# First loads, layer norms ahead of parameters, heads by halves, and four buffers for the weight composition in a decoder layer

## The chip, the cores and the metric

One Trainium2 chip, one of its cores. The metric is the device time of one execution in microseconds (us); the kernel is built for eight sequences of 512 positions and 256 features. A core has five engines with an instruction stream each: TensorE (PE in the rows; its weight loads are PEld), VectorE (DVE), ScalarE (ACT), GpSimd (POOL) and SyncE (SP). They meet through semaphores. DMAs are issued here from SP's queue and, in the composition, from ScalarE's queue as well (SPq and ACTq in the rows).

## The reference

A pre-norm decoder layer: differential attention with cosine logits, cross attention to a context, and a feed-forward layer whose two weight matrices are composed from chosen low-rank primitives.

```python
def compose_weight(logits, A, B):           # 64 primitives of rank 64, 32 are taken
    vals, idx = jax.lax.top_k(logits, 32)
    w = jax.nn.softmax(vals)
    return jnp.einsum('k,kir,kro->io', w, A[idx], B[idx])

def self_attention(x):                      # x: (8, 512, 256), layer norm already applied
    q, k, v = x @ Wq.T, x @ Wk.T, x @ Wv.T  # 8 heads; q and k each in two parts of 16
    scale = 15 * sigmoid(raw) * (1 + 0.5 * tanh(head_delta - head_delta.mean()))
    L1, L2 = l2norm(q1) @ l2norm(k1).T * scale, l2norm(q2) @ l2norm(k2).T * scale
    G = tanh(delta_gain * (L1 - L2))
    lam = exp(sum(lambda_q1 * lambda_k1)) - exp(sum(lambda_q2 * lambda_k2)) + 0.5
    y = (softmax(L1 + G) - lam * softmax(L2 - G)) @ v
    y = y * rsqrt(mean(y * y) + 1e-5) * subln_weight * 0.5
    return y @ Wo.T + bo

x = x + self_attention(layernorm(x))
x = x + cross_attention(layernorm(x), ctx)  # 16 heads of 16, masked softmax
W1 = compose_weight(fc1_logits, fc1_A, fc1_B)   # A: (64, 256, 64), B: (64, 64, 1024)
W2 = compose_weight(fc2_logits, fc2_A, fc2_B)   # A: (64, 1024, 64), B: (64, 64, 256)
return x + gelu(layernorm(x) @ W1) @ W2
```

## The kernel before

The kernel runs in five stages on one core: set-up, self attention, cross attention, composition of W1 and W2, and the feed-forward layer. Everything is written out by hand: each engine's stream stands in one function, in the order in which it is to run, and every dependence is a semaphore. `link` makes an instruction of VectorE or GpSimd wait for the one before it.

**Loads.** SP issues nine loads of constants and weights (self weights `ws`, `cst`, `scalars`, `sub`, `bo_all`, cross weights `wx`, `lr`, `lc`, `io`; L335 to L337), all on one semaphore, `s_const`, and then the eight sequences `xs[:, b]` on `s_x` (L341). TensorE and VectorE wait for all nine, VectorE later for all of x (L1637).

**Parameters and choice.** VectorE negates part of the query weights, scales `sub` (L1358 to L1361), and then works out the scales and lambda from `scalars` (L1363 to L1382), with ScalarE for tanh and exp (L935 to L940). Then comes the choice of primitives (L1619 to L1635, TensorE's part L638 to L646): ranks by comparison, weights into `pw`, indices into `idx`. After that `statistics(0)`, `normalise(0)` and `statistics(1)` start the layer norms of the first two sequences; GpSimd works out the deviations (`deviations`). GpSimd has meanwhile set several tiles by memset, among them three rows of `kx` (L1135), which lies in the tile `heads`.

**Heads.** The list `ahead` holds the projections of the first sequence: transposes of the normalised x, q and k (evacuated to `raw`), their squares, the sums of squares (`ss`), v. SP takes the sums through DRAM (`spread_norms`), GpSimd makes inverse norms of them (`inverse_norms`, 13 steps), SP spreads these into `sq`, and GpSimd's `parts` scales four tiles j of `raw` and splits each into two 16-bit parts (j = 0, 1 are q, j = 2, 3 are k; c = j % 2 is the half of the heads). `spread_heads` waits for all four, writes the parts to DRAM in ten DMAs, waits for these, and reads them back in eight as `heads`, in the layout that the score matmuls want. Only then can TensorE begin the scores (`difference` L595). `second` holds the same projections for the second sequence; its q and k are evacuated into `raw` once `parts` has released it.

**Attention loops.** `self_sequence` runs a sequence in 32 tiles (8 heads by 4 key blocks), with the projections of later sequences in between; heads of sequence b + 1 are spread while sequence b is at work, in one of two halves of the tile. The cross attention runs in a like manner.

**Composition.** 32 primitives are taken in 16 pairs, each pair on 128 partitions (64 each). `load_primitive` reads two indices and issues four DMAs for one primitive of a pair; `pa1`, `pb1`, `pa2`, `pb2` have two buffers, which lie in tiles that the attention no longer needs. SP loads pairs 0 and 1 near the end of the cross attention (L466 to L468); after that `load_primitives` runs on SP for one primitive of the pair and on ScalarE's queue for the other, and reloads a buffer when `composed` says that its pair has been used. VectorE scales two tiles of a pair (`weigh`, L1704 and L1705), and TensorE does `compose_first` (L856) and `compose_second` (L863), which sum up in eight PSUM banks. The last pair runs in the other order, and ScalarE and VectorE take W1 and W2 out.

## Time and profile before

| what | us |
|---|---|
| median of three runs (1766.14 to 1772.57) | 1771.14 |
| profiled execution, time | 1772.42 |
| its span | 1770.6 |
| TensorE / VectorE / ScalarE / GpSimd busy | 1534.5 / 1023.4 / 881.3 / 492.9 |
| set-up, to the first score matmul: 0 to 106.87 | 106.87 |
| attention: 106.87 to 1403.96 | 1297.09 |
| composition: 1403.96 to 1536.34 | 132.38 |
| feed-forward: 1536.34 to the end | 234.26 |

The span is what the trace covers, from the first instruction to the last; the time is some 2 us more. An engine's busy time over the whole span is a mean over stages with different limits, so each stage is read by itself. The granted clock is that of TensorE: 1.0 stands for 2.4 GHz and 0.5 for 1.2 GHz, and a value between them is a mean over a stretch. A DMA share of 1 means that all 16 transfer engines are busy.

### The profile page before, as it was taken

To read this page: it belongs to the slowest core of one execution; us is meant where nothing else is said; L and a number is where in the kernel's file an instruction comes from. 1 tells how busy PE (TensorE), PEld (TensorE's weight loads), DVE (VectorE), ACT (ScalarE), POOL (GpSimd) and SP (SyncE) were. 2 spreads that over 40 slices of the span, in tenths; PEclk is the share of its full clock that TensorE was granted. 3 is DMA by queue.
4 is the path that set the end of the run, shared out by engine and by line. 5 is a ranking of instruction groups with operands and counts; after the bars stand their busy time and mean duration, and the time that the engine had idled before them with its cause. 6 is when DMAs were issued, how large, how long until landed. Compare 5 with 4: busy or idle time off the path is not lost.

```text
span 1770.6 us, 23472 instructions
## 1 busy us (share of the span) xinstructions
PE 1534.5 (87%) x6690; PEld 667.9 (38%) x6690; DVE 1023.4 (58%) x1993; ACT 881.3 (50%) x1157; POOL 492.9 (28%) x881
## 2 busy tenths in 40 slices
PE   2369999989898989967888999999989688999999
PEld 1112232323233333313333434334333355576766
DVE  4148878777878778766766777777665200112120
ACT  0147767776776777733545565565656100122221
POOL 4412415060606053334353343633610000000000
PEclk9779999999999999978999999999999999999999
DMA  4133130303131222042333333333330356300000
GB/s 151 38 88 86 29 78 29 78 29 77 43 63 59 51 79 60 23 122 75 93 103 101 90 97 96 104 100 102 82 83 16 86 139 156 81 18 18 18 18 24
DMA packets 99827, 127.58 MB, mean 72 GB/s; under 512 B 9334, under 2 KB 85814, under 8 KB 98454
## 3 DMA queue, kind: packets, MB, share of 16 engines
q1 hardware_dynamic: 95260, 117.36, 24.6%
q10 hardware_dynamic: 4480, 9.18, 2.1%
q8 instruction: 40, 0.66, 0.2%
q14 instruction: 47, 0.39, 0.1%
HBM read 91.46 MB, written 35.05 MB: 71 GB/s over the span
## 4 chain that ended last, share of the span: by engine, by line
PE 64%; DVE 14%; issue 8%; ACT 5%; DMA 5%; SPq 3%; POOL 2%; ACTq 0%; DVEq 0%; POOLq 0%
PE psum L605 9%; PE psum L734 6%; PE psum L915 6%; PE psum L906 6%; PE psum L708 5%; PE psum L720 4%; PE psum L698 3%; DVE SS L1433 3%; PE psum L576 3%; DVE mx L1564 3%; PE psum L685 3%; PE psum L595 3%; PE psum L618 3%; PE psum L856 3%; PE psum L588 2%
## 5 line engine op out<-in xcount | busy, mean ns | idle before, releaser
L1433 DVE SCALAR_TENSOR_TENSOR SS<-psum,cs,G 128x512 f32<-128x512 f32 x512 | 358.2, 745 | 159.0 <-ACT G L956 136.3
L1564 DVE TENSOR_REDUCE mx<-psum 128x1 f32<-128x512 f32 x480 | 313.0, 688 | 140.9 <-PE psum L708 137.3
L1036 ACT ACTIVATE PP<-psum 128x1024 f32<-128x1024 f32 x256 | 257.4, 1023 | 176.4 <-PE psum L720 169.3
L962 ACT ACTIVATE PP<-SS 128x1024 f32<-128x1024 f32 x256 | 269.6, 1053 | 33.7 <-DVE SS L1433 31.7
L605 PE MATMUL psum<-PP,v 128*64 128x512 f32 x1024 | 280.1, 626 | 4.9 <-ACT PP L962 4.8
L956 ACT ACTIVATE G<-psum,cs 128x512 f32<-128x512 f32 x256 | 175.8, 687 | 160.9 <-PE psum L595 149.2
L708 PE MATMUL psum<-heads 96*128 96x512 bf16 x480 | 173.0, 390 | 16.9 <-DVE mx L1564 13.0
L720 PE MATMUL psum<-heads 99*128 99x512 bf16 x508 | 155.5, 389 | 16.9 <-issue 16.2
L734 PE MATMUL psum<-PP,vx 128*32 128x512 f32 x1024 | 141.3, 622 | 4.7 <-ACT PP L1036 4.7
L1111 ACT ACTIVATE heads<-psum 128x512 f32<-128x512 f32 x64 | 38.2, 597 | 160.5 <-PE psum L906 160.5
L708 PEld LDWEIGHTS psum<-heads 96*128 96x128 bf16 x480 | 46.9, 98 | 186.7 <-DVE mx L1564 141.4
L1505 DVE TENSOR_TENSOR xs<-psum,xs 128x512 f32 (+1 forms) x16 | 11.1, 692 | 181.5 <-PE psum L915 181.5
L595 PE MATMUL psum<-heads 128*128 128x512 f16 x256 | 99.9, 390 | 16.9 <-DMA heads<-scr_k 15.1
L915 PE MATMUL psum<-PP,heads 128*128 128x256 f32 x512 | 112.6, 381 | 0.7 <-ACT heads L1111 0.7
L906 PE MATMUL psum<-xnT,PP 128*128 128x512 f32 x256 | 111.3, 592 | 1.3 <-ACT xnT L950 1.3
L618 PE MATMUL psum<-heads 64*128 64x512 f16 x512 | 100.9, 391 | 8.0 <-DVE SS L1433 6.8
L915 PEld LDWEIGHTS psum<-PP,heads 128*128 128x128 f32 x512 | 96.6, 190 | 15.2 <-ACT heads L1111 1.5
L1153 POOL TENSOR_SCALAR mbias<-mbias 128x128 int32<-128x128 int32 x8 | 3.0, 369 | 355.0 <-POOLq L1172 355.0
L576 PE MATMUL psum<-xnT,ws 128*128 128x512 f32 x128 | 66.8, 654 | 27.4 <-DVE raw L1444 26.0
L856 PE MATMUL psum<-v,SS 128*128 128x512 f32 x128 | 66.8, 670 | 25.1 <-DVE sq L1705 21.2
L1245 POOL TENSOR_TENSOR part<-raw,zero 128x512 bf16<-128x512 f32 x32 | 34.1, 1065 | 166.3 <-ACT raw L1058 166.3
L605 PEld LDWEIGHTS psum<-PP,v 128*64 128x64 f32 x1024 | 51.2, 136 | 66.9 <-issue 52.6
(197 smaller groups left out, 1932.0 us busy)
## 6 DMA issues: line engine op xcount, KB each, us to landing
scr_xk<-part SPq DMA_DIRECT2D x96, 128.0 KB
heads<-scr_xk SPq DMA_DIRECT2D x32, 384.0 KB, 4.2
sq<-scr_n SPq DMA_DIRECT2D x32, 256.0 KB
heads<-scr_q SPq DMA_DIRECT2D x32, 256.0 KB, 6.2
heads<-scr_k SPq DMA_DIRECT2D x32, 256.0 KB, 7.0
v<-in_mask SPq DMA_DIRECT2D x8, 1024.0 KB, 5.0
scr_k<-part SPq DMA_DIRECT2D x48, 128.0 KB
scr_xq<-part SPq DMA_DIRECT2D x48, 128.0 KB
```

The lines of the kernel that those rows point to most:

```text
L605: last = nc.tensor.matmul(ACC[64 * half:64 * half + 64], v1[:, par, kb, h], PP[:, kb // 2, 2 * (kb % 2) + half], start=(kb == 0), stop=(kb ...
L618: nc.tensor.matmul(PAIR[kb % 2][half][:], heads[r, 2 * par + 1, h, kb * P:(kb + 1) * P], heads[r, 2 * par, h, :], start=True, stop=True).t ...
L708: last = nc.tensor.matmul(o, qx[0:XK, head, t * P:(t + 1) * P], kx[0:XK, head, :], start=True, stop=not masked)
L720: last = nc.tensor.matmul(o[:], kx[0:XK + 3, head, kb * P:(kb + 1) * P], qx[0:XK + 3, head, :], start=True, stop=not masked)
L734: last = nc.tensor.matmul(XACC[32 * j:32 * j + 32], vx[:, kb, 4 * g + j], PP[:, kb % 2, j], start=(kb == 0), stop=(kb == NB - 1))
L906: last = nc.tensor.matmul(bank[f % 4][:], w1[:, c, f * P:(f + 1) * P], xnT[:, c], start=(c == 0), stop=(c == KC - 1))
L915: last = nc.tensor.matmul(bank[4 + t // 2][:, (t % 2) * D:(t % 2 + 1) * D], hT[:, f, t * P:(t + 1) * P], w2[:, f], start=(f == 0), stop=(f ...
L956: nc.scalar.activation(G[:, kb % 2], DIFF[:], ACT.Tanh, scale=cs[:, 2, h:h + 1]).then_inc(tanh_done, 1)
L962: nc.scalar.activation(PP[:, kb // 2, 2 * (kb % 2):2 * (kb % 2) + 2], SS[:, kb % 2], ACT.Exp).then_inc(exp_done, 1)
L1036: nc.scalar.activation(PP[:, kb % 2, 2 * p:2 * p + 2], psum[:, 2 * p:2 * p + 2], ACT.Exp, scale=float(XD) ** -0.5).then_inc(xexp_done, 1)
L1433: vec.scalar_tensor_tensor(SS[:, kb % 2, half], PAIR[kb % 2][half][:], cs[:, half, h:h + 1], G[:, kb % 2], ALU.mult, (ALU.add, ALU.subtrac ...
L1564: vec.tensor_reduce(mx[:, i % NB, 4 * g + i // NB:4 * g + i // NB + 1], MAXB[i % 2], AX.X, ALU.max, negate=True).then_inc(m_done, 1)
```

## The change

- **First loads.** x[0], `cst`, `ws` and `sub` are issued first, on a semaphore of their own, `s_first`, for which TensorE, VectorE and ScalarE now wait. The other constants follow, then x[1] to x[7], and `wx` is last.
- **Order on VectorE and ScalarE.** The layer norms of the first two sequences and the evacuations of the first one's q, k and sums stand ahead of the parameters and the choice of primitives; on ScalarE and TensorE, too, the parts that serve these come behind the first sequence's jobs and ahead of the second's. VectorE waits for x[1] to x[7] ahead of `statistics(1)`.
- **Order on GpSimd and SP.** The memsets of `mxp` and `kx` come behind `deviations(1)`; SP's save of the three rows (`scr_one`) comes behind the first `spread_heads`.
- **Heads by halves.** `parts` goes through the tiles in the order 0, 2, 1, 3. SP writes each half of the heads when its two tiles are split, and reads each half back in eight DMAs of half the size when its own writes have landed. `scr_written` and `heads_ready` become a pair of semaphores each. The first sequence's scores start when the first half is there, and wait for the second half at the sixteenth tile; later sequences wait for both halves.
- **Four buffers.** `pa1`, `pb1`, `pa2`, `pb2` have four buffers each (`DEEP`), and SP loads four pairs ahead.

```diff
+DEEP = 4
...
+        raw_flat, part_flat = raw[:].rearrange("p a s -> p (a s)"), part[:].rearrange("p i j s -> p (i j s)").bitcast(F32)
+        pa1 = [SS[:].rearrange("p a j s -> p (a j s)")[:, i * D:(i + 1) * D] for i in range(DEEP)]
+        pb1 = [v1[:].rearrange("p a t h c -> p (a t h c)")[:, i * F:(i + 1) * F] for i in range(DEEP)]
+        pa2 = [raw_flat[:, 0:F], raw_flat[:, F:2 * F], part_flat[:, 0:F], part_flat[:, F:2 * F]]
+        pb2 = [sq[:].rearrange("p a s -> p (a s)")[:, i * D:(i + 1) * D] for i in range(DEEP)]
...
+            with engine.Fori(1, NPAIR // DEEP) as jj:
+                for i in range(DEEP):
+                    engine.wait_ge(composed, jj * DEEP + (i + 1))
+                    load_primitive(engine, jj * DEEP + i, i, two)
...
-            n_const = 0
-            for dst, src in ((ws[:], w_self), (cst[:], consts), (scalars[:], params), (sub[:], subln), (bo_all[:], bo),
-                             (wx[:], w_cross), (lr[:], lrow), (lc[:], lcol), (io[:], iota)):
+            for dst, src in ((xs[:, 0], x[0]), (cst[:], consts), (ws[:], w_self), (sub[:], subln)):
+                sp.dma_start(dst, src).then_inc(s_first, 16)
+            for dst, src in ((scalars[:], params), (lr[:], lrow), (lc[:], lcol), (io[:], iota), (bo_all[:], bo)):
                 sp.dma_start(dst, src).then_inc(s_const, 16)
-                n_const += 16
-            assert n_const == N_CONST
-            for b in range(B):
+            for b in range(1, B):
                 sp.dma_start(xs[:, b], x[b]).then_inc(s_x, 16)
+            sp.dma_start(wx[:], w_cross).then_inc(s_const, 16)
...
                 if not isinstance(n, int) or n:
-                    sp.wait_ge(heads_ready, at(n, 128, 0))
+                    for c in range(KC):
+                        sp.wait_ge(heads_ready[c], at(n, 128, 0))
                     if not isinstance(n, int):
                         sp.wait_ge(l_ps, n * TILES * 2 - TILES * 2)
-                sp.wait_ge(parts_ready, 1 + at(n, 4, 4))
                 for c in range(KC):
+                    sp.wait_ge(parts_ready, 1 + at(n, 4, 2 * c + 2))
                     for i in range(2):
                         sp.dma_start(scr_q[4 * c:4 * c + 4, :, i].rearrange("h two d s -> (h two) d s"),
-                                     part16[:, i, c, :]).then_inc(scr_written, 16)
+                                     part16[:, i, c, :]).then_inc(scr_written[c], 16)
                     for j, i in ((0, 0), (1, 1), (2, 0)):
                         sp.dma_start(scr_k[4 * c:4 * c + 4, :, j].rearrange("h two d s -> (h two) d s"),
-                                     part16[:, i, 2 + c, :]).then_inc(scr_written, 16)
-
-                sp.wait_ge(scr_written, at(n, 160, 160))
-                for half in range(2):
-                    for i in range(2):
-                        p0 = 64 * half + 32 * i
-                        sp.dma_start(heads[p0:p0 + 32, 2 * par], scr_q[:, half].rearrange("h j d s -> (j d) h s")
-                                     ).then_inc(heads_ready, 16)
-                        sp.dma_start(heads[p0:p0 + 32, 2 * par + 1], scr_k[:, half, i:i + 2].rearrange("h j d s -> (j d) h s")
-                                     ).then_inc(heads_ready, 16)
+                                     part16[:, i, 2 + c, :]).then_inc(scr_written[c], 16)
+                for c in range(KC):
+                    h = slice(4 * c, 4 * c + 4)
+                    sp.wait_ge(scr_written[c], at(n, 80, 80))
+                    for half in range(2):
+                        for i in range(2):
+                            p0 = 64 * half + 32 * i
+                            sp.dma_start(heads[p0:p0 + 32, 2 * par, h], scr_q[h, half].rearrange("h j d s -> (j d) h s")
+                                         ).then_inc(heads_ready[c], 16)
+                            sp.dma_start(heads[p0:p0 + 32, 2 * par + 1, h],
+                                         scr_k[h, half, i:i + 2].rearrange("h j d s -> (j d) h s")
+                                         ).then_inc(heads_ready[c], 16)
 
             ahead, second, first, middle, sixth, last, behind = schedule()
+            spread_norms(0, ahead)
+            spread_heads(0, 0)
             sp.wait_ge(ones_set, 2)
             sp.dma_start(scr_one, kx[XK:XK + 3]).then_inc(ones_saved, 16)
-            spread_norms(0, ahead)
-            spread_heads(0, 0)
...
-                    for i in range(2):
+                        sp.wait_ge(xscr_written[c], 144 * B)
+                    for i in range(DEEP):
                         for two in range(2):
                             load_primitive(sp, i, i, two)
...
+            nc.tensor.nop().then_inc(composed, DEEP)
             nc.tensor.nop().then_inc(pv_done, NB)
-            pe.wait_ge(s_const, N_CONST)
+            pe.wait_ge(s_first, N_FIRST)
...
+                    if not before and t + 1 == TILES // 2:
+                        pe.wait_ge(heads_ready[1], 128)
                     if t + 1 < TILES:
...
                     elif more:
-                        pe.wait_ge(heads_ready, at(b, 128, 256))
+                        for c in range(KC):
+                            pe.wait_ge(heads_ready[c], at(b, 128, 256))
...
+            ahead, second, first, middle, sixth, last, behind = schedule()
+            for job in ahead.each(AFTER_NEXT | NEXT):
+                self_job(job, ahead, 0, 0)
+            pe.wait_ge(s_const, N_CONST)
             for n in range(2):
                 pe.wait_ge(hot_ready, n + 1)
                 nc.tensor.matmul(bank[n][0:1, 0:TOPK], io[:, NPRIM + TOPK:], hot[:], start=True, stop=True)
                 nc.tensor.matmul(bank[n][:, 64:65], eb[:], es[:], start=True, stop=True)
...
-            ahead, second, first, middle, sixth, last, behind = schedule()
-            for job in ahead.each(AFTER_NEXT | NEXT):
-                self_job(job, ahead, 0, 0)
...
-            pe.wait_ge(heads_ready, 128)
+            pe.wait_ge(heads_ready[0], 128)
...
             for i in range(2):
                 compose_second(i, i == 0, False).then_inc(composed, 1)
-            with pe.Fori(1, NPAIR // 2 - 1) as jj:
-                for i in range(2):
-                    compose(jj * 2 + i, i)
-            compose(NPAIR - 2, 0)
+            for i in range(2, DEEP):
+                compose(i, i)
+            with pe.Fori(1, NPAIR // DEEP - 1) as jj:
+                for i in range(DEEP):
+                    compose(jj * DEEP + i, i)
+            for i in range(DEEP - 1):
+                compose(NPAIR - DEEP + i, i)
             pe.wait_ge(weighted, 2 * NPAIR)
-            compose_second(1, False, True).then_inc(w_ps, 1)
-            compose_first(1, False, True).then_inc(w_ps, 1)
+            compose_second(DEEP - 1, False, True).then_inc(w_ps, 1)
+            compose_first(DEEP - 1, False, True).then_inc(w_ps, 1)
...
-            act.wait_ge(s_ptan, 1)
-            nc.scalar.activation(scalars[:, C_CHD:C_CHD + H], scalars[:, C_CHD:C_CHD + H], ACT.Tanh).then_inc(s_pexp, 1)
...
-            for n in range(2):
-                act.wait_ge(s_lmax, n + 1)
-                nc.scalar.activation(ee[:, n:n + 1], lc[:, n:n + 1], ACT.Exp, bias=lmax[:, n:n + 1]).then_inc(s_ee, 1)
-            act.wait_ge(s_par, 1)
+            act.wait_ge(s_first, N_FIRST)
...
                 evacuate_job(job, 0)
+            act.wait_ge(s_ptan, 1)
+            nc.scalar.activation(scalars[:, C_CHD:C_CHD + H], scalars[:, C_CHD:C_CHD + H], ACT.Tanh).then_inc(s_pexp, 1)
...
+            for n in range(2):
+                act.wait_ge(s_lmax, n + 1)
+                nc.scalar.activation(ee[:, n:n + 1], lc[:, n:n + 1], ACT.Exp, bias=lmax[:, n:n + 1]).then_inc(s_ee, 1)
             for job in second.each({"xT", "q", "k"}):
                 if job[0] == "xT":
                     evacuate_job(job, 1)
                 else:
                     square(job)
+            act.wait_ge(s_par, 1)
...
-            pool.wait_ge(v1_ones, 1)
-            nc.gpsimd.memset(mxp[:], 0.0).then_inc(ones_set, 1)
-            pool.wait_ge(ones_set, 1)
-            nc.gpsimd.memset(kx[XK:XK + 3], 1.0).then_inc(ones_set, 1)
-            pool.wait_ge(ones_set, 2)
...
                 if not isinstance(n, int) or n:
-                    pool.wait_ge(scr_written, at(n, 160, 0))
-                for j in range(4):
+                    for c in range(KC):
+                        pool.wait_ge(scr_written[c], at(n, 80, 0))
+                for j in (0, 2, 1, 3):
...
             deviations(0)
             deviations(1)
+            nc.gpsimd.memset(mxp[:], 0.0).then_inc(ones_set, 1)
+            pool.wait_ge(ones_set, 1)
+            nc.gpsimd.memset(kx[XK:XK + 3], 1.0).then_inc(ones_set, 1)
+            pool.wait_ge(ones_set, 2)
             inverse_norms(0)
             parts(0)
+            pool.wait_ge(s_const, N_CONST)
             add_bias(0)
...
-            dve.wait_ge(s_const, N_CONST)
+            dve.wait_ge(s_first, N_FIRST)
...
-
-            chd = scalars[:, C_CHD:C_CHD + H]
-            link(vec.tensor_reduce(mv[:, 0, 0:1], chd, AX.X, ALU.add))
...
+            ahead, second, first, middle, sixth, last, behind = schedule()
+            new_turn()
+            statistics(0)
+            normalise(0)
+            dve.wait_ge(s_x, 16 * (B - 1))
+            statistics(1)
+            for job in ahead.each({"q", "k", "ss"}):
+                evacuate_job(job, 0, 0)
+            normalise(1)
+            dve.wait_ge(s_const, N_CONST)
+            chd = scalars[:, C_CHD:C_CHD + H]
+            link(vec.tensor_reduce(tot[:], chd, AX.X, ALU.add))
+            link(vec.tensor_scalar(tot[:], tot[:], 1.0 / H, None, ALU.mult))
...
+            vec.tensor_copy(newm[:], scalars[:, C_LQ1:C_LQ1 + 1]).then_inc(s_ptan, 1)
+            dve.wait_ge(s_pexp, 4)
...
+            vec.tensor_scalar(nlam[:], nlam[:], -LAMBDA_INIT, None, ALU.add).then_inc(s_par, 1)
+            dve.wait_ge(s_par, 1)
...
-            dve.wait_ge(s_x, 16 * B)
-            ahead, second, first, middle, sixth, last, behind = schedule()
-            new_turn()
-            statistics(0)
-            normalise(0)
-            statistics(1)
-            for job in ahead.each({"q", "k", "ss"}):
-                evacuate_job(job, 0, 0)
-            normalise(1)
...
+            for i in range(2, DEEP):
+                dve.wait_ge(pair_loaded[i], 128)
+                weigh(i, i)
             new_turn()
             layer_norm(0, fn_ready)
-            with dve.Fori(1, NPAIR // 2) as jj:
-                for i in range(2):
+            with dve.Fori(1, NPAIR // DEEP) as jj:
+                for i in range(DEEP):
                     dve.wait_ge(pair_loaded[i], jj * 128 + 128)
-                    weigh(jj * 2 + i, i)
...
-N_CONST = 9 * 16
+N_FIRST, N_CONST = 4 * 16, 6 * 16
```

## Rows read from the trace of the kernel before

**Rows 1.** Windows: set-up and composition; busy us, granted clock, DMA share, GB/s

```profile
0.00:106.87 106.87, 30.13 (x89) 15.12 (x89) 26.43 (x81) 10.86 (x22) 38.29 (x67) 0.81 0.36 106
...
1403.96:1536.34 132.38, 111.16 (x370) 71.48 (x371) 13.57 (x51) 2.06 (x4) 0.00 (x0) 0.95 0.56 139
```

**Rows 2.** Timeline (start, length, engine) of VectorE, GpSimd, TensorE, 10 to 36

```profile
10.77 0.23 DVE L1342 CAST identb<-cst 128x128 bf16<-128x128 f32 x1 [9.60 <-DMA io<-in_iota]
...
11.18 0.15 DVE L1361 TENSOR_SCALAR sub<-sub 128x1 f32<-128x1 f32 x1
...
12.37 6.92 POOL L1135 MEMSET heads<- 3x8192 bf16 x1
...
14.00 5.33 DVE L1376 TENSOR_SCALAR scalars<-scalars 128x8 f32<-128x8 f32 x1
...
28.43 1.41 DVE L1413 BATCH_NORM_STATS2 st<-xs 128x6 f32<-128x256 f32 x4
...
35.73 1.94 PE L572 MATMUL psum<-cst,xn 128*128 128x128 f32 x8 [7.93 <-issue]
```

**Rows 3.** Timeline of GpSimd, from the inverse norms to the bias

```profile
55.33 0.30 POOL L1153 TENSOR_SCALAR mbias<-mbias 128x128 int32<-128x128 int32 x1 [14.05 <-POOLq L1172]
...
72.18 1.26 POOL L1189 TENSOR_TENSOR raw<-raw,sq 128x512 f32<-128x512 f32 x1 [10.74 <-DMA sq<-scr_n]
...
84.67 2.35 POOL L1180 TENSOR_TENSOR xs<-xs,bo_all 128x1024 f32<-128x1024 f32 x1
```

**Rows 4.** Chain of waits (start, length, what) from the split to the heads

```profile
84.74 0.60 SPq L368
...
90.27 3.80 DMA scr_k<-part
...
94.09 0.34 SPq L378
...
97.43 9.19 DMA heads<-scr_k
```

**Rows 5.** Timeline of TensorE in the composition: two second half-steps

```profile
1423.00 3.62 PE L863 MATMUL psum<-sq,raw 128*128 128x256 f32 x16
...
1429.88 3.62 PE L863 MATMUL psum<-sq,raw 128*128 128x256 f32 x16
```

**Rows 6.** Waits (waiter, line, releaser: total us, times, longest)

```profile
PE psum L856 <- DVE sq L1705: 21.2, 7, 6.1
...
PE psum L595 <- DMA heads<-scr_k: 15.1, 1, 15.1
```

**Rows 7.** Windows: what the DMA queues had moved while the first loads landed

```profile
0.00:7.10 7.10, 0.00 (x0) 0.00 (x0) 0.17 (x2) 1.30 (x2) 5.59 (x9) 1.00 0.74 231
...
7.10:10.74 3.64, 0.00 (x0) 0.00 (x0) 0.00 (x0) 0.00 (x0) 0.00 (x0) 1.00 0.93 349
```

**Rows 8.** Timeline of VectorE and ScalarE: evacuations and last square

```profile
42.18 0.69 DVE L1444 TENSOR_SCALAR raw<-psum 128x512 f32<-128x512 f32 x1 [4.82 <-PE psum L576]
...
84.82 1.29 DVE L1444 TENSOR_SCALAR raw<-psum 128x512 f32<-128x512 f32 x2 [32.48 <-POOL part L1191]
...
92.51 0.63 ACT L981 ACTIVATE sq<-raw 128x512 f32<-128x512 f32 x1 [1.77 <-DVE raw L1444]
```

**Rows 9.** Windows: the transfer of the first batch's heads

```profile
96.00:106.00 10.00, 0.00 (x0) 0.00 (x0) 0.00 (x0) 0.00 (x0) 0.00 (x0) 0.50 1.09 190
```

**Rows 10.** Timeline: batch 1's last read of heads, TensorE's first job in batch 1

```profile
163.35 0.45 SPq L380 DMA_DIRECT2D heads<-scr_k  x1
...
185.33 1.05 PE L579 MATMUL psum<-sq,cst 128*32 128x512 f32 x4
```

**Rows 11.** Timeline: SP's first load of a pair, VectorE's scaling of the second

```profile
1367.82 0.58 SPq L322 DMA_DIRECT2D SS<-in_a1t  x1
...
1385.85 0.35 DVE L1704 TENSOR_SCALAR SS<-SS,pw 128x256 f32<-128x256 f32 x1 [7.66 <-DMA sq<-in_b]
```

**Rows 12.** Windows: loads of pairs 2 and 3 while TensorE waits

```profile
1411.10:1417.20 6.10, 0.01 (x1) 0.00 (x1) 0.61 (x2) 0.00 (x0) 0.00 (x0) 0.82 1.03 259
```

More of the change, by code:

```diff
@@ L861, in compose_second @@
                 for f in range(FC):
-                    last = nc.tensor.matmul(bank[4 + f // 2][:, (f % 2) * D:(f % 2 + 1) * D], pa2[:, i, f * P:(f + 1) * P],
-                                            pb2[:, i], start=(first and f % 2 == 0), stop=final, skip_group_check=True)
+                    last = nc.tensor.matmul(bank[4 + f // 2][:, (f % 2) * D:(f % 2 + 1) * D], pa2[i][:, f * P:(f + 1) * P],
+                                            pb2[i], start=(first and f % 2 == 0), stop=final, skip_group_check=True)
                 return last
```

75 lines of the change are left out of this document (32 added, 43 removed).

## The prediction

> **What bounds the kernel now.** I read the stages first [rows 1]: set-up lasts until TensorE's first score matmul at 106.87 us, and the composition of the feed-forward weights runs from 1403.96 to 1536.34. Between and behind them lie the attention loops and the feed-forward loop, which the change leaves alone apart from queues. In set-up TensorE is busy for 30 of 107 us: this stage is a chain of dependent steps, not one engine's load. In the composition TensorE is busy for 111 of 132 us, so it is the bound there except where it waits. Then I followed each chain in order of time.
>
> The front of set-up [rows 2]: VectorE starts at 10.77, when the last of nine constant loads has landed, and works on parameters and the choice of primitives until the first layer norm at 28.43. One 128x8 instruction there takes 5.33 us; it ends at 19.33, together with a memset of GpSimd (12.37 + 6.92 = 19.29). TensorE transposes at 35.73. Behind that lies a chain by GpSimd and the queues [rows 3, 4]: inverse norms at 55.33, the split from 72.18 to 84.7, ten writes, and only when all have landed eight reads from 94.09, the last of which lands at 106.62.
>
> The composition [rows 5]: undisturbed, the second half-step of one pair follows that of the pair before after 6.88 us (1423.00 to 1429.88). But TensorE waits seven times, 21.2 us in all, for the scaled weights [rows 6], which wait for the loads. A buffer is reloaded only when its pair has been used, and with two buffers just one pair of work covers a load.
>
> **The change part by part, on the profiled execution (1772.42 us; its span is 1770.60).**
>
> *First loads.* What is waited for first is now x[0] (0.52 MB), the constants (0.08), the self weights (1.05) and a vector: 1.65 MB in place of 2.36. By 7.1 us the trace has moved 231 GB/s x 7.1 = 1.64 MB, by 10.74 another 1.27 [rows 7]. The old wait ended with 2.91 MB moved, 0.55 MB or 1.6 us after its own share. Bounds for the new end: 7.1 (no such lag) to 8.7 (the same lag); I take 8.1, nearer to the row that has the lag. For the other x 5.54 MB must have moved; the 2.63 MB beyond 10.74 take 7.5 us at 349 GB/s: 18.3. The cross weights go to the end of SP's queue; the second group of constants, to which they belong, is first waited for at about 33 us.
>
> *Parameters and choice behind the layer norms.* From the landing to the first statistics VectorE now has 0.56 us of work (10.77 to 11.18 + 0.15). So they start at 8.1 + 0.56 = 8.7 in place of 28.43, and the chain up to the spread moves 19.8 us ahead (19.1 to 20.8). What could hide that: the second batch's statistics need all x (18.3) and then some 1.9 us; they end at 20.2, and the first evacuation of q behind them on VectorE (42.18 before [rows 8]) is due at 22.4. GpSimd's second deviations end near 24, the memset that now follows them near 31.5, and its inverse norms are due at 55.33 - 19.8 = 35.5: 4 us of cover. The moved work took 17.2 us (11.2 to 28.4), 5.1 of it the stall; it now runs on VectorE from about 33 to 46, while VectorE would wait for the split. ScalarE's and TensorE's parts of it stand ahead of the second batch's transposes and projections, which can't be evacuated before the split ends (65.4): 19 us cover them, less some 7 for that work itself.
>
> *A new neighbour.* The parameter steps now run beside GpSimd's inverse norms, which are on the path. The 5.33 us row shows that an instruction of one of the two can hold up the other's. GpSimd has 13 steps there; if each were held as long as its first lasts (0.30 us [rows 3]) that would be 3.9 us. Few can meet, so I take 0.5, with ends of 0 and 3.9.
> The Trainium skill ("SBUF — State Buffer", SBUF: two separate sides) says that the two engines share a pair of ports under an exclusive lock, held for a whole instruction, by VectorE only in a two-port mode or with two SBUF inputs. The 5.33 us row agrees with a lock; by the rule the evacuations from PSUM are free of the moved memset, and the sum stays; if they were not, the time would be that of the third rival.
>
> The split then starts at 72.18 - 19.8 + 0.5 = 52.9 and ends at 65.4.
>
> *Heads by halves.* Two of four tiles are split after 6.2 us (half of 84.67 - 72.18), so the first five writes are out while the others are made. Ten issues took 5.5 us (84.74 to 90.27 [rows 4]), so the second five go out by 68.2, and the reads of the first half follow at once; before, the reads began 9.4 us after the split. The eight reads took 12.5 us from first issue to last landing; at the 190 GB/s of their stretch [rows 9] the 2.1 MB are 11 of it. Half the bytes are 5.5 us less: 7.0, plus 1.0 because the second writes are still landing (3.80 us after their last issue [rows 4]) when the reads begin, plus 0.25 to the first matmul: 76.5. From the end of the split that is 11.1 us where it was 22.1. Bounds: 10.1 (no interference) to 16.6 (both halves land together).
> Is anything else late? The second batch's q and k are released by the end of the split; their last square ended 93.14 - 84.7 = 8.4 us after it [rows 8], so 73.8: nearly 3 us of cover. The second half of the heads is wanted at the sixteenth tile, some 30 us on.
> So set-up shortens by 106.87 - 76.5 = 30.4 us.
>
> *Eight more read issues per batch.* At most 0.45 us each, 3.6 per batch on SP. They are hidden: batch 1's last read was issued at 163.35, and 9.2 us later, as long as the first batch's took [rows 4], is 172.5; batch 1 began on TensorE shortly before 185.33 [rows 10]; the first reads now go earlier besides. One wait of TensorE for heads stands in the whole run, the first [rows 6]. I cost it at 0; without that cover it would be 25 us over seven batches. The new order within the split and waits by halves on GpSimd cost nothing by the same cover.
>
> *Four buffers.* SP now issues four pairs ahead. The first two took from 1367.82 to 1385.85 with SP alone [rows 11]; two more, 18 us on, are there at 1403.9, and wanted when both second half-steps (3.62 us each [rows 5]) are done, at 1411.2. VectorE scales them ahead of a feed-forward layer norm that is wanted 100 us on. After that a load may take three pairs of work, 20.6 us; it took 9 (half of those 18). The loads must keep 1.31 MB (640 KB per primitive, two in a pair) per 6.88 us, 190 GB/s; with two pairs in flight the trace moved 259 GB/s [rows 12], which is 5.1 us per pair. So no wait is left: 7.2 + 14 x 6.88 = 103.5 us against 132.4, a gain of 28.9 (the 21.2 of waits, and matmuls that ran at 1.2 GHz behind some of them: the granted clock was 0.95 over the stage [rows 1]). It can't be more. The lower end: at 170 GB/s, between the 139 of the whole stage [rows 1] and that row, nearer to the former, 7.7 us per pair, 11.5 us are lost again.
>
> **Sum.** 1772.42 - 30.4 - 28.9 = 1713.1; the profiled execution lies 1.3 above the median of the three runs (1771.14), so the forecast is 1712.
>
> **The rivals.**
> 1. *Loads bound the composition.* Each transfer still covers 64 partitions, and the same two queues issue them. If the rate sustained is 170 GB/s, 17.4 us are gained there: 1723. For it: the whole stage moved 139 GB/s. Against: that includes the idle part of each load, and 259 was seen. Chance 0.12.
> 2. *The halves land together.* If the second reads share the transfer engines evenly with the first, these land 5.5 us later: 1717. For it: sixteen transfers are in flight. Against: one queue issues them in order. Chance 0.14.
> 3. *The moved memset blocks the evacuations of q and k.* At about 24.5 to 31.5 it lies across them; held back for its 6.9 us they give 1719. Against: two evacuations took 1.29 us [rows 8] beside a 2.35 us instruction of GpSimd [rows 3]. Chance 0.06.
> 4. *Slower than before:* more loads in flight slow each other in the composition. It decides where a pair takes longer than (132.4 + 30.4 - 7.2) / 14 = 11.1 us, 118 GB/s; at 100 GB/s a pair takes 13.1 and the time is 1799. For it: the stage as a whole moved only 139 GB/s [rows 1]. Against: the 259 of [rows 12]. Chance 0.02.
> 5. *The change doesn't do what it says:* the parameter chain sets the start of the scores in place of the split. It would have to be 12 us longer than I take it; at 17 us longer the time is 1717. Chance 0.02.
> The forecast keeps 0.64, within 1703 to 1719.
>
> **How the numbers follow.** Low end: first loads at 7.1 (-1.0), no blocking (-0.5), halves at 10.1 (-1.0), and the lowest of the three runs (-5): 1704; first tiles at the full clock would add a little: 1703. High end: rival 1 whole and some of the blocking (+4): 1727. Outside lie rival 4 and sums of several. 0.5%, about what a measurement of this kernel can tell from no change, is 9 us; every case but rival 4 is far beyond it: faster 0.97, same 0.01, slower 0.02.
>
> **What would show it.** First statistics near 8.7 and transposes near 16; the split at 53 to 65; the first score matmul at 76.5; no wait for heads at the sixteenth tile; the composition 103.5 us long, its clock near 1.0, with TensorE never waiting for a scaled pair. Wrong would make it: x landing after 20, a long VectorE or GpSimd instruction in the middle of set-up, or pairs that follow each other by more than 6.9 us.

## The result and the profile after

The changed kernel takes 1714.29 us (median of four runs, 1713.79 to 1716.59) where the kernel before took 1771.86 beside it: a ratio of 0.968, 95% interval 0.9652 to 0.9708. The forecast was 1712. The profiled execution took 1716.59 us with a span of 1714.8, so the span is 55.8 us shorter; the steps had added up to 59.3. (Medians and ratios leave disturbed runs out: these are two of the six of the last kernel below, of 1826.67 and 3696.38 us, which nothing here explains.)

By stages, as windows of the kernel after (columns as in [rows 1]):

```profile
0.00:79.51 79.51, 33.95 (x89) 16.95 (x89) 22.73 (x81) 10.73 (x22) 38.38 (x67) 0.79 0.42 135
1376.94:1480.50 103.56, 103.56 (x370) 70.11 (x371) 13.28 (x51) 2.07 (x4) 0.00 (x0) 1.00 0.60 152
```

Set-up is 27.36 us shorter (106.87 to 79.51; predicted 30.4), the composition 28.82 (132.38 to 103.56; predicted 28.9). What lies between takes 1297.43 us (before 1297.09) and the feed-forward 234.30 (234.26): 27.36 + 28.82 - 0.34 - 0.04 = 55.8. In the composition TensorE is now busy all the time, at the full clock; [rows 1] had 111 of 132 us at 0.95. Of the 3.5 us by which the span misses the forecast, 3.0 are in set-up.

Set-up, from the timelines of VectorE, TensorE, ScalarE and GpSimd (start, length, engine, line; in brackets the idle time and what ended it), to be held against [rows 2, 3, 8]:

```profile
9.41 0.23 DVE L1358 CAST identb<-cst 128x128 bf16<-128x128 f32 x1 [8.24 <-DMA sub<-in_subln]
9.89 1.39 DVE L1408 BATCH_NORM_STATS2 st<-xs 128x6 f32<-128x256 f32 x4
17.36 1.94 PE L578 MATMUL psum<-cst,xn 128*128 128x128 f32 x8 [17.36 <-DVE xn L1418]
18.56 1.28 ACT L972 ACT_TABLE_LOAD   x1 [18.42 <-PE psum L578]
19.29 1.41 DVE L1408 BATCH_NORM_STATS2 st<-xs 128x6 f32<-128x256 f32 x4 [2.18 <-DMA xs<-in_x]
20.99 9.60 PE L582 MATMUL psum<-xnT,ws 128*128 128x512 f32 x16 [1.69 <-ACT xnT L972]
25.79 6.92 POOL L1220 MEMSET heads<- 3x8192 bf16 x1
27.19 0.69 DVE L1439 TENSOR_SCALAR raw<-psum 128x512 f32<-128x512 f32 x1 [1.69 <-PE psum L582]
...
54.90 1.26 POOL L1199 TENSOR_TENSOR raw<-raw,sq 128x512 f32<-128x512 f32 x1 [10.46 <-DMA sq<-scr_n]
...
67.48 1.17 SPq L371 DMA_DIRECT2D scr_q<-part  x2
...
70.53 0.46 SPq L382 DMA_DIRECT2D heads<-scr_q  x1
...
79.51 0.58 PE L601 MATMUL psum<-heads 128*128 128x512 f16 x1 [4.80 <-DMA heads<-scr_k]
```

VectorE starts on its first loads at 9.41 and goes straight to the statistics. The long memset lies across the evacuations, and an evacuation beside it takes 0.69 us as ever. The second writes begin at 67.48, when the split ends; the reads follow at 70.53. In the chain of waits the two transfers that set-up waits for at its ends are these, landing at 9.38 and 79.26:

```profile
2.12 7.26 DMA sub<-in_subln
...
73.87 5.39 DMA heads<-scr_k
```

The rows in which the new order costs something. In the kernel before, ScalarE loaded its table while all waited for the first loads, and the projections came 2.63 us after the transposes:

```profile
0.99 1.28 ACT L936 ACT_TABLE_LOAD   x1 [0.85 <-PEq L1784]
...
38.36 2.93 PE L576 MATMUL psum<-xnT,ws 128*128 128x512 f32 x3 [0.69 <-ACT xnT L968]
```

After, the load stands behind the transposes (18.56, above), and the projections come 3.63 us after them. And this is one parameter step of VectorE beside GpSimd's inverse norms, with its neighbours there, and the same step when these have ended (timelines of the kernel after):

```profile
38.30 0.31 POOL L1162 TENSOR_SCALAR mbias<-mbias 128x128 int32<-128x128 int32 x1 [5.59 <-POOLq L1181]
40.07 0.54 DVE L1646 TENSOR_SCALAR c<-lr,lc 64x64 f32<-64x64 f32 x1
40.11 0.46 POOL L1167 TENSOR_TENSOR mbias<-mbias 128x128 f32<-128x128 f32 x1
...
43.98 0.46 POOL L1167 TENSOR_TENSOR mbias<-mbias 128x128 f32<-128x128 f32 x1
44.94 0.23 DVE L1646 TENSOR_SCALAR c<-lr,lc 64x64 f32<-64x64 f32 x1
```

VectorE's step is held (0.54 against 0.23 us); GpSimd's chain is not: from its first step to the write behind its last one it takes 38.30 to 44.52, 6.22 us, where it took 6.18 before (55.33 to 61.51).

The composition, two second half-steps as in [rows 5]:

```profile
1387.35 3.62 PE L873 MATMUL psum<-sq,part 128*128 128x256 f32 x16
1394.24 3.62 PE L873 MATMUL psum<-sq,part 128*128 128x256 f32 x16
```

and all that TensorE waits for from 1376 to 1481 (waits; us in total, times, longest):

```profile
PE psum L873 <- DVE xs L1581: 0.9, 1, 0.9
```

The pitch is 6.89 us throughout, and the 21.2 us of [rows 6] are gone.

### The profile page after: what moved, and what is told of

The parts are those of the page before. It is cut to its first block, busy times and chain, and to the rows that moved or that the text cites. A ratio compares the mean times of both kernels' runs of the same rounds, so it can differ in the third digit from the quotient of the medians.

```text
span 1714.8 us, 23505 instructions
## 1 busy us (share of the span) xinstructions
PE 1535.1 (90%) x6690; PEld 668.9 (39%) x6690; DVE 1016.9 (59%) x1993; ACT 881.2 (51%) x1157; POOL 493.8 (29%) x881
## 4 chain that ended last, share of the span: by engine, by line
PE 68%; DVE 13%; issue 7%; ACT 5%; DMA 2%; POOL 2%; SPq 1%; DVEq 0%; ACTq 0%; POOLq 0%
PE psum L611 10%; PE psum L744 7%; PE psum L928 7%; PE psum L919 6%; PE psum L718 5%; PE psum L730 4%; PE psum L708 4%; DVE SS L1428 4%; PE psum L866 3%; PE psum L582 3%; PE psum L873 3%; DVE mx L1559 3%; PE psum L695 3%; PE psum L594 3%; PE psum L601 3%
## 5 line engine op out<-in xcount | busy, mean ns | idle before, releaser
L1500 DVE TENSOR_TENSOR xs<-psum,xs 128x512 f32 (+1 forms) x16 | 11.1, 692 | 181.6 <-PE psum L928 181.6
L588 PE MATMUL psum<-cst,acc 128*128 128x128 f32 x256 | 43.0, 292 | 39.4 <-ACT acc L990 33.4
```

## The experiments

All ratios are to the kernel before, timed beside each. Where one stage is meant, the text goes by the trace.

**Four buffers alone.** The kernel before with the composition's part of the change.

```diff
+DEEP = 4
...
-            with engine.Fori(1, NPAIR // 2) as jj:
-                for i in range(2):
+            with engine.Fori(1, NPAIR // DEEP) as jj:
+                for i in range(DEEP):
```

> The kernel before with the four composition buffers alone. Theory (set-up and composition are separate stages in a row, and each gives its own part): the composition takes 103.5 us in place of 132.4, set-up stays at 106.9, so 28.9 us under the kernel before: about 1743. Rival (part of what the composition gains with the whole change comes from the shifted start or from the clock, not from the buffers): a composition of 110 us or more, 1750 or more.

1742.56 us, ratio 0.9836 (0.9814 to 0.9858): 27.6 less than the 1770.17 beside it. From the first composition matmul to the last, 1389.66 to 1511.63 is 121.97 us; in the changed kernel the same stretch takes 121.90 and before it took 150.76. So the buffers give their 28.8 us by themselves, and nothing of the composition's gain comes from set-up.

**Heads in one piece.** The changed kernel without the halves.

```diff
-                    sp.wait_ge(parts_ready, 1 + at(n, 4, 2 * c + 2))
+                    sp.wait_ge(parts_ready, 1 + at(n, 4, 4))
...
+                for c in range(KC):
+                    sp.wait_ge(scr_written[c], at(n, 80, 80))
                 for half in range(2):
                     for i in range(2):
```

> The changed kernel with the heads in one piece again: the split in the old order, ten writes, a wait for all, eight reads, and TensorE waits for all of them. Theory (the halves take 10 us out of the way from the split to the first score matmul): the first score matmul at 89.5 in place of 79.5, time 1724. Rival (the second half's reads share the queues with the first's, so the halves give only what the earlier writes give, some 5 us): 84.5 and 1719.

1724.47 us, ratio 0.9751 (0.9728 to 0.9774). Timeline: the end of the split, where GpSimd goes on to the bias, and the first score matmul:

```profile
64.34 2.35 POOL L1186 TENSOR_TENSOR xs<-xs,bo_all 128x1024 f32<-128x1024 f32 x1
...
86.46 0.59 PE L599 MATMUL psum<-heads 128*128 128x512 f16 x1 [14.64 <-DMA heads<-scr_k]
```

22.1 us lie between them, as in the kernel before; with halves it is 12.1 (67.41 to 79.51). The halves are worth 10 us. (The matmul came at 86.46 and not 89.5 because this execution reached the end of the split 3.1 us sooner: VectorE started at 8.36, and the projections and the spread were quicker too.)

**Parameters in front again.** The changed kernel with parameters and choice ahead of the layer norms on all three engines; the memset stays where the change put it. (`wx` is counted with the x, so that the parameters don't wait for it.)

```diff
             new_turn()
+            dve.wait_ge(s_const, N_CONST)
+            chd = scalars[:, C_CHD:C_CHD + H]
...
             statistics(0)
             normalise(0)
...
-            dve.wait_ge(s_const, N_CONST)
-            chd = scalars[:, C_CHD:C_CHD + H]
...
```

> The changed kernel with parameters and choice of primitives in front of the layer norms again, on VectorE, ScalarE and TensorE (the cross weights are no longer among the loads that they wait for; the large memset stays behind the second deviations). Theory (the front is a chain on VectorE, and all of the moved work was hidden): the work without the 5.1 us stall is 12 us, so first statistics at about 22 to 23, first score matmul at about 91, 1726. If the ordering of this work is worth less than its length, because x or the constants land late anyway: first statistics under 18 and a time under 1721.

1725.04 us, ratio 0.9746 (0.9719 to 0.9773). Timelines of VectorE and TensorE:

```profile
11.07 0.23 DVE L1620 TENSOR_SCALAR scalars<-scalars,tot 128x8 f32<-128x8 f32 x1
...
30.01 1.94 PE L578 MATMUL psum<-cst,xn 128*128 128x128 f32 x8 [7.92 <-issue]
...
89.83 0.38 PE L601 MATMUL psum<-heads 128*128 128x512 f16 x1 [4.83 <-DMA heads<-scr_k]
```

The transposes come 12.65 us later than in the changed kernel, the scores 10.3. The step that took 5.33 us in [rows 2] takes 0.23 although the parameters are back in front: the stall was the memset's. So the order gives 10 to 13 us. What moving the memset gives no run shows by itself: the row says 5.1, and this kernel's scores are 17.0 us earlier than before (89.83 for 106.87), of which halves (10) and loads (1.4 to 2.5, next run) leave 4.5 to 5.6.

**Loads in the old order.** The changed kernel, all nine constants issued ahead of x[0].

```diff
-            for dst, src in ((xs[:, 0], x[0]), (cst[:], consts), (ws[:], w_self), (sub[:], subln)):
-                sp.dma_start(dst, src).then_inc(s_first, 16)
+            for dst, src, done in ((ws[:], w_self, s_first), (cst[:], consts, s_first), (scalars[:], params, s_const),
+                                   (sub[:], subln, s_first), (bo_all[:], bo, s_const), (wx[:], w_cross, s_const),
+                                   (lr[:], lrow, s_const), (lc[:], lcol, s_const), (io[:], iota, s_const)):
+                sp.dma_start(dst, src).then_inc(done, 16)
+            sp.dma_start(xs[:, 0], x[0]).then_inc(s_first, 16)
```

> The changed kernel with the loads in the old order: the nine constants, then x[0], then the other x; the order of the work on the engines stays the new one. It tells what the load order alone is worth. Theory A, bytes in order: 2.88 MB must move before x[0] is there, which in the kernel before was the case at 10.7 us; with some lag x[0] lands at 11.5 to 12, VectorE starts at about 11.9 in place of 9.4, and everything up to the first score matmul moves by 2.5 us: about 82.0, time 1716.8. Theory B, the loads share the transfer engines so evenly that x[0] ends with the other x: statistics near 18, first score matmul near 88, time 1723.

1718.46 us, ratio 0.9699 (0.968 to 0.9719). VectorE starts at 11.94 (timeline), the scores at 80.89:

```profile
11.94 0.23 DVE L1358 CAST identb<-cst 128x128 bf16<-128x128 f32 x1 [10.77 <-DMA xs<-in_x]
```

The new load order gives 2.5 us at VectorE; at the scores the trace has 1.4 of it, in the medians 4.2, and the intervals overlap. It is the smallest part.

**Why the first loads end at 9.4 and not 8.1: three runs.** First, `sub`, which lands last, goes into the second group.

```diff
-            for dst, src in ((xs[:, 0], x[0]), (cst[:], consts), (ws[:], w_self), (sub[:], subln)):
+            for dst, src in ((xs[:, 0], x[0]), (cst[:], consts), (ws[:], w_self)):
```

> The changed kernel with the 128-number vector moved from the first group of loads to the second; its scaling moves behind the layer norms. Theory A (the first wait ends 1.6 us after its bytes have moved because this load of 4-byte rows lands last): VectorE starts at about 7.8 in place of 9.4, the first score matmul comes 1.6 earlier, 1712.7. Theory B (the bytes themselves set it, the start of the queues being slower than taken): VectorE starts at 9.0 or later, time within 0.5 us of the changed kernel's 1714.3.

1713.8 us, ratio 0.9677 (0.9648 to 0.9707): nothing that can be told from the changed kernel. The weights now land last, and VectorE starts at 9.20. Second, SP holds the second group back until the first has landed.

```diff
+            sp.wait_ge(s_first, N_FIRST)
             for dst, src in ((scalars[:], params), (lr[:], lrow), (lc[:], lcol), (io[:], iota), (bo_all[:], bo)):
```

> The changed kernel, but SP waits for the four loads of the first group before it issues anything else. In the changed kernel the first group (1.65 MB) landed at 9.4 us, when about 2.08 MB had moved. Theory A, the 0.43 MB of the second group that moved beside it cost the time: the first group lands as soon as 1.65 MB have moved, near 7.8, VectorE starts at about 8.0 in place of 9.4, the first score matmul comes 1.4 us earlier; the other x land at about 20.5 in place of 19.3, which the wait for the projections covers. Time 1712.9. Theory B, the first group is limited by its own rate or by latency: VectorE starts at 9.2 to 9.4 as before, and nothing is gained: 1714.3, or a little more if the later x now set the second sequence's statistics.

1715.48 us, ratio 0.968 (0.9661 to 0.9698). Windows of this kernel, and VectorE's start:

```profile
0.00:5.00 5.00, 0.00 (x0) 0.00 (x0) 0.17 (x2) 0.02 (x1) 4.47 (x9) 1.00 0.64 206
5.00:6.00 1.00, 0.00 (x0) 0.00 (x0) 0.00 (x0) 0.00 (x0) 1.00 (x1) 1.00 1.00 401
6.00:7.00 1.00, 0.00 (x0) 0.00 (x0) 0.00 (x0) 0.00 (x0) 0.12 (x1) 1.00 0.51 181
7.00:8.00 1.00, 0.00 (x0) 0.00 (x0) 0.00 (x0) 0.00 (x0) 0.00 (x0) 1.00 0.08 33
8.00:9.00 1.00, 0.00 (x0) 0.00 (x0) 0.00 (x0) 0.00 (x0) 0.00 (x0) 1.00 0.02 8
8.60:9.03 0.43, 0.00 (x0) 0.00 (x0) 0.00 (x0) 0.00 (x0) 0.00 (x0) 1.00 0.01 0
```
```profile
9.05 0.23 DVE L1359 CAST identb<-cst 128x128 bf16<-128x128 f32 x1 [7.88 <-DMA sub<-in_subln]
```

By 7.0 us 206 x 5 + 401 + 181 = 1612 KB of the 1650 have moved, yet the wait ends at 9.03. In between the last 41 KB trickle in: a DMA share of 0.08 is about one of the 16 transfer engines at work, and only from 8.60 on does nothing more come. (The other x came 4 us later than in the changed kernel, the second statistics at 23.37 for 19.29, and at 24.18 in the third run; the expectations had 1.2 and 2 us. That delays the evacuations, so VectorE's start tells more here than the median.) Third, both edits together.

> The changed kernel with both edits to the first loads together: the vector sub goes into the second group, and SP issues that group only when x[0], the constants and the self weights have landed. Each edit alone left VectorE's start at 9.1 to 9.2 us (9.4 in the changed kernel). Theory A, two causes end at about the same time, the neighbours' bytes and the slow landing of sub (128 rows of 4 bytes each): with both gone VectorE starts when the 1.65 MB are there, which the held run had moved by 7.0 us, so at 7.2 to 8.0, and the first score matmul comes near 77.5. Theory B, a large load has a lag of its own of some 2 us behind its bytes: VectorE still starts at 9 or later. The other x land about 2 us later than in the changed kernel, which the projections cover. Time 1712.5 by A, 1714 by B.

1711.66 us, ratio 0.9661 (0.9642 to 0.9681); VectorE starts at 9.37 all the same, released by the weights. Their chain piece, and windows of this kernel:

```profile
1.66 7.68 DMA ws<-in_w_self
```
```profile
0.00:7.00 7.00, 0.00 (x0) 0.00 (x0) 0.17 (x2) 0.02 (x1) 5.60 (x9) 1.00 0.68 211
7.00:8.00 1.00, 0.00 (x0) 0.00 (x0) 0.00 (x0) 0.00 (x0) 0.00 (x0) 1.00 0.37 156
8.00:8.75 0.75, 0.00 (x0) 0.00 (x0) 0.00 (x0) 0.00 (x0) 0.00 (x0) 1.00 0.08 33
8.75:9.10 0.35, 0.00 (x0) 0.00 (x0) 0.00 (x0) 0.00 (x0) 0.00 (x0) 1.00 0.00 0
```

The weights land at 9.34. So it was neither the neighbours' bytes nor the small vector: the theory that two causes end together fell. The start is where the second theory put it, but not for its reason, a lag of 2 us behind the bytes. Here too the load has a tail: the rate falls to 156 and then to 33 GB/s, and the wait ends at most 0.6 us behind the last bytes (0.4 us in the held run). What comes late is the last share of the bytes, through few of the 16 transfer engines; why these finish so unevenly stays open. The Trainium skill ("SBUF — State Buffer", The DMA setup-cost knee) puts some 2 us on every transfer beside its bytes, most of it the confirmation that the last byte has landed; these traces have at most 0.4 and 0.6 us from the last bytes to the end of the wait, and the measurement decides. Nor is 9.41 a sharp number: with the same first loads VectorE started at 8.36, 9.41, 9.51, 9.81, 9.99 and 10.24 in six of the kernels here.

**The table load early.** An activation on one column, ahead of ScalarE's wait for the first loads.

```diff
+            act.wait_ge(s_warm, 1)
+            nc.scalar.activation(warm[:, 1:2], warm[:, 0:1], ACT.Tanh)
             act.wait_ge(s_first, N_FIRST)
```

> The changed kernel with one ScalarE tanh of a zeroed tile ahead of everything, so that ScalarE's table is loaded at the start. Theory (the 1.28 us table load that now stands in front of the first evacuation of the transposes lies on the chain): projections at about 19.8 in place of 21.0, the first score matmul 1.2 earlier, 1713.1. Rival (another chain, the arrival of all x, is as late): no change, 1714.3.

1713.6 us, ratio 0.9676 (0.9653 to 0.9698). Timelines of ScalarE and TensorE:

```profile
1.01 1.28 ACT L951 ACT_TABLE_LOAD   x1 [0.88 <-PEq L1809]
...
17.46 1.94 PE L580 MATMUL psum<-cst,xn 128*128 128x128 f32 x8 [17.46 <-DVE xn L1423]
20.09 8.70 PE L584 MATMUL psum<-xnT,ws 128*128 128x512 f32 x16 [0.69 <-ACT xnT L976]
```

From transposes to projections it is 2.63 us again: the moved table load cost 1.0 us of the path. In the median that is 0.7, within the scatter of runs.

**More bytes per pair.** From the fifth pair on, each pair's loads also fetch 1.05 MB into a buffer that nobody uses: 2.36 MB in place of 1.31.

```diff
+                if more:
+                    src, k = ((b1, 0), (a2t, 1))[n]
+                    engine.dma_start(spare[p0:p0 + R, 2 * i + k], src[bass.ds(r, 1)].rearrange("o r n -> (o r) n")
+                                     ).then_inc(pair_loaded[i], 16)
```

> The changed kernel in which each load of pairs 4 to 15 moves 2.36 MB in place of 1.31 (two of a primitive's four tiles are read a second time into a spare tile that nobody reads). Theory (queues give 259 GB/s for these 64-partition loads): 9.1 us per pair for twelve pairs, so the last pair is scaled about 112 us after the first reload, and the composition takes about 124 us, 20 more: 1735. At 208 GB/s, the sum of the page's 64-partition rate and the 6% that a second half adds (Trainium skill, SBUF — State Buffer, Door 1: The DMA port swizzle): 11.3 us per pair, 1761. At 170 GB/s, the first rival of the prediction: 13.9 us per pair, 1792.

1724.73 us, ratio 0.9734 (0.9706 to 0.9762). The loads now bind, and show their rate (a window of the stage, and VectorE's scaling of two pairs):

```profile
1400.00:1475.00 75.00, 65.57 (x217) 40.84 (x216) 5.54 (x18) 0.00 (x0) 0.00 (x0) 0.98 1.05 283
```
```profile
1413.55 0.35 DVE L1727 TENSOR_SCALAR SS<-SS,pw 128x256 f32<-128x256 f32 x1 [7.77 <-DMA heads<-in_a2t]
1421.90 0.35 DVE L1727 TENSOR_SCALAR SS<-SS,pw 128x256 f32<-128x256 f32 x1 [7.74 <-DMA heads<-in_a2t]
```

A pair takes 8.35 us and the queues hold 283 GB/s, more than the 259 that the expectation took, so the loss is 10 us and not 21. At that rate the change's own 1.31 MB need 4.6 us of the 6.89: the first rival is out by a wide margin.

**Reads ahead of the second writes.** The first half's reads are issued as soon as its own writes have landed, in front of the second half's writes on SP.

```diff
-                for c in range(KC):
                     h = slice(4 * c, 4 * c + 4)
                     sp.wait_ge(scr_written[c], at(n, 80, 80))
```

> The changed kernel in which SP issues the eight reads of the first half as soon as its own writes have landed, ahead of the second half's writes, for every sequence. Theory (the reads of the first half start late because SP stands at the second half of the split, and then share the queues with its writes): first read at about 67.5 to 68 in place of 70.5, the first score matmul at 76.2, where the second sequence's squares end; time 1711. Rival (in later sequences the second writes stand behind eight reads, heads arrive later than TensorE wants them): waits for heads at sequence ends, 1714 or more.

1712.09 us, ratio 0.9656 (0.9633 to 0.968). Timeline: first read, first score matmul.

```profile
66.97 0.35 SPq L381 DMA_DIRECT2D heads<-scr_q  x1
...
74.10 0.38 PE L600 MATMUL psum<-heads 128*128 128x512 f16 x1
```

The scores start 6.8 us after the split (67.34) in place of 12.1, and without a wait: the chain of this kernel runs through the second sequence's projections instead:

```profile
68.24 5.94 PE psum L581 x8
```

Those are what is late next; their last square ends at 75.56, and the scores, at 74.10, did not wait for it as the expectation had it. TensorE comes to the scores without idling, behind 5.9 us of projections, and the matmul takes 0.38 us where it took 0.58: over the first 20 us of the scores the mean granted clock is 1.00, which is 2.4 GHz, against 0.89 in the changed kernel, where TensorE had waited 4.8 us just before. Of 5.4 us at the scores 2.2 reach the median.

**All three repairs.** `sub` later, table early, reads ahead.

> The vector later, the table early and the reads ahead together in the changed kernel. Theory (they stand in the same chain one behind the other, and the squares of the second sequence that bound the third move along with the first two): 1.6 + 1.2 + 3.2 = 6 us less, first score matmul at 73.5, 1708.3. Rival (arrival of all x, at about 19, which the second statistics want, becomes the bound once the front is earlier): 1710 or more.

1710.13 us, ratio 0.9643 (0.9618 to 0.9668). The scores start at 73.17, 6.3 us sooner than in the changed kernel, as the theory has it; the median is 4.2 lower, not 6. From the scores to the first composition matmul the traces here take between 1274.6 and 1282.0 us (this one 1281.9, the changed kernel 1279.1), without an order that I could find in them, so where the other 2 us went stays open.

**x[0] by itself.** The last kernel, and x[0] on a semaphore of its own: the statistics run while the weights still land; what needs the weights comes behind them.

```diff
+            sp.dma_start(xs[:, 0], x[0]).then_inc(s_x0, 16)
+            for dst, src in ((cst[:], consts), (ws[:], w_self)):
...
+            dve.wait_ge(s_x0, 16)
             statistics(0)
+            dve.wait_ge(s_first, N_FIRST)
+            nc.vector.tensor_copy(identb[:], ident).then_inc(prepared, 1)
...
             normalise(0)
```

> The kernel with all three repairs (sub in the second group, the table load early, reads of the first half ahead of the second writes: 1710.1), and x[0] on a semaphore of its own, so that the statistics of the first sequence run while the self weights are still landing; the two preparations of VectorE that need the weights and the constants come behind them, and GpSimd's first memsets no longer wait for these. Theory A, x[0], issued first, lands first, at 5 to 6 us: statistics at 5 to 6 in place of 9.5, transposes at about 13.2 in place of 16.9; the evacuations then wait some 1.5 us for the second sequence's statistics (x there at 19.4), so the first score matmul comes 2.2 us earlier, at 71.0, and the time is 1708. Theory B, the three loads share the transfer engines evenly and land together: statistics at 9 as before, no gain, 1710.

1704.88 us (median of four runs, 1703.49 to 1708.77), ratio 0.9632 (0.9611 to 0.9654). Timelines of VectorE and TensorE:

```profile
4.45 1.41 DVE L1409 BATCH_NORM_STATS2 st<-xs 128x6 f32<-128x256 f32 x4 [3.24 <-DMA xs<-in_x]
...
12.09 1.94 PE L581 MATMUL psum<-cst,xn 128*128 128x128 f32 x8 [12.09 <-DVE xn L1419]
...
19.95 1.41 DVE L1409 BATCH_NORM_STATS2 st<-xs 128x6 f32<-128x256 f32 x4 [8.12 <-DMA xs<-in_x]
...
69.03 0.38 PE L604 MATMUL psum<-heads 128*128 128x512 f16 x1 [0.46 <-DMA heads<-scr_k]
```

x[0] lands at 4.4, first as it was issued; the scores come 10.5 us sooner than in the changed kernel and 4.1 sooner than in the kernel just above, where 2.2 were expected. What ends last in front of the evacuations is now the second sequence's x at 19.95, as expected. It is the fastest median here; against the kernel just above the intervals overlap.

## Why the prediction was nearly right

- **Composition, exact.** 103.5 predicted, 103.56 measured, by the mechanism named: no wait for scaled pairs, pitch 6.89, clock 1.00. The first and the fourth rival fall with it (152 GB/s taken, 283 to be had).
- **"I take 8.1" for the first loads, wrong: 9.41**, beyond its upper end of 8.7 (which the scatter of 8.36 to 10.24 straddles). The term that failed is the lag, set between none and 1.6 us on the premise that the loads keep the rate of the queue up to their last byte. In the two held runs they don't: by 7.0 us 1612 KB and 211 x 7 = 1477 KB of the 1650 were there, and the rest took until 8.6 and 8.75. In the changed kernel other loads move at that time, so its own rows can't show such a tail. Statistics (9.89 for 8.7) and transposes (17.36 for 16) inherit 1.2 to 1.4 us. The other x landed late as well (19.3 for 18.3), and the projections covered it.
- **A step that was left out: the table load.** The part on parameters said that ScalarE's share was covered, and did not ask what else came first with it. The automatic load goes in front of the first activation; moved, that one lies on the path: 1.0 us.
- **"A new neighbour", 0.5: measured 0.04.** The hold-up was real, but what it lengthened was VectorE's steps, which had 18 us to spare (the parameters end at 49.0, the split at 67.4). By the Trainium skill ("SBUF — State Buffer", Who interferes with whom) whoever issues first gets the shared ports and the other waits. The rows don't bear that out by their start times: VectorE's step of 0.54 us starts at 40.07, just ahead of GpSimd's at 40.11, which takes the usual 0.46. What decides between the two stays open.
- **The memset (third rival): refuted.** Evacuations beside it take 0.69 us. By the rule that the prediction cites from the Trainium skill ("SBUF — State Buffer", SBUF: two separate sides), VectorE takes the shared ports only in a two-port mode or with two SBUF inputs; these evacuations read PSUM, and the trace agrees.
- **Split 52.9, measured 54.90:** 1.4 + 1.0 - 0.4.
- **Halves: 11.1 us from the split's end, measured 12.06.** Mechanism right, size short by 1.0: the 7.0 + 1.0 us for the reads with their neighbours were 8.7 (70.53 to 79.26, the landing in the chain of waits), and the second writes took 0.3 longer to go out. The second rival's full sharing (16.6) did not happen. The cover behind it, "nearly 3 us", was 3.4 (the last square ends at 76.1, the scores start at 79.51).
- **Extra read issues, parameter chain (fifth rival): free, as costed.** In the self attention TensorE waits for heads once, 4.8 us, and the parameters end long before the split. ("One wait in the whole run" overlooked a second in both kernels, in the cross attention: 8.0 us before, 8.2 after.)

Together 1.4 + 1.0 - 0.4 + 1.0 = 3.0 us of set-up. That the forecast is only 2.3 us off the median owes something to luck: on the profiled executions it is 1713.1 against 1716.59. And 3 us is what single executions differ by: with the same order of work ahead of it, the split begins at 54.90 here, at 54.31 with more bytes per pair and at 51.84 with the heads in one piece, against the 52.9 that was forecast.

## What to carry to other kernels

When a block of work is moved behind another, list what the first instruction of each engine brings along, a table load above all, and where that now falls. Give what is needed first a semaphore of its own as well as the first place in the queue: x[0] was there at 4.4 us while the group to which it belonged in the changed kernel was there at 9.4. Where a double buffer shows a wait each time it comes round (here seven waits, one every second pair), look at the landing time against the work that covers it, before any rate.

## What the runs showed of the hardware

- Two queues of loads, each covering 64 partitions, held 283 GB/s over 75 us. The Trainium skill ("SBUF — State Buffer", "Can I just issue two DMAs to hit both halves?") reports 6% for a second transfer on the other half; with the 196 GB/s that the Trainium skill has for one half ("SBUF — State Buffer", Door 1: The DMA port swizzle) I estimate 208. This trace differs, and the measurement decides.
- The same first loads, issued in the same order, released VectorE anywhere from 8.36 to 10.24 us after the start.
- A load of 1.65 MB with nothing beside it moved 1612 KB in 7.0 us and the last 41 KB in another 1.6, at a DMA share of 0.08 and less; the wait for it ended 0.4 us later.
- A small VectorE step beside GpSimd's steps took 0.54 us for 0.23, while GpSimd's 6.2 us chain was the same with and without such steps.
